# Two small f32 statistics products of a layer-norm, rewritten as bf16 products

## The edit

The mean's product takes bf16 operands: ScalarE writes the scaled row 32 of `ps[6]` into row 32 of `mB` (zeroed once in the setup), and a product with `sel`, a 128 x 128 matrix whose row 32 is ones and whose other rows are zero, spreads it. The joined squares are divided by 4096 and split on VectorE into a rounded bf16 value and its bf16 remainder, which lie in the room of `acc[0]`; two bf16 products with ones sum both into one PSUM tile. In the first half of a pass that tile is `ps[1]` instead of `ps[7]`, so that this product no longer waits for the copy to `mB`, and it is issued one step earlier. GpSimd starts the next half's sums once the products have read `acc[0]`.

```diff
@@ setup, vector
                         V.memset(auxb[:, :], 0.0).then_inc(v_zero, 1)
+                        ch.count(V.memset(mB[:, :], 0.0))
@@ setup, sync
-                nc.sync.dma_start(out=invn[:, :], in_=invnd.ap()).then_inc(d_invn, 16)
@@ vector
+        def hilo(i):
+            return acc[0][:, 256 * i:256 * i + 256].bitcast(BF16)
@@ add_square, add_square_x: the waits for pe_ex before the first sum go
@@ join_squares
-                V.tensor_add(acc[1][:, :], acc[1][:, :], acc[0][:, :]).then_inc(v_ex, 1)
+                own(V.tensor_add(acc[1][:, :], acc[1][:, :], acc[0][:, :]), last=False)
+                self_done()
+                own(V.tensor_scalar_mul(hilo(0), acc[1][:, :], 1.0 / D4), last=False)
+                self_done()
+                V.scalar_tensor_tensor(hilo(1), acc[1][:, :], 1.0 / D4, hilo(0), OP.mult, OP.subtract).then_inc(v_ex, 1)
@@ vector_main, start
+            V.tensor_copy(sel[:, :], grid(eyeb, 32, (0, 128))).then_inc(v_hl, 1)
@@ scalar
+            def chain_row(h):
+                S.wait_ge(pe_st, 16 * (h + 1))
+                if h:
+                    S.wait_ge(v_cen[(h - 1) % 2], 16 * ((h + 1) // 2))
+                S.activation(mB[32:33, :], ps[6][32:33, :], AF.Copy, scale=1.0 / D4).then_inc(a_row, 1)
             def chain_ex(h):
-                S.copy(stat[64:96, :], ps[7][64:96, :]).then_inc(a_st, 1)
+                S.copy(stat[64:96, :], ps[7 if h % 2 else 1][64:96, :]).then_inc(a_st, 1)
             def chain_mean(h):
-                if h:
-                    S.wait_ge(v_cen[(h - 1) % 2], 16 * ((h + 1) // 2))
@@ scalar, order of the first half's statistics
                     elif c == 1:
+                        chain_row(h0)
                         chain_stat(h0)
                     elif c == 3:
                         chain_mean(h0)
-                    elif c == 5:
+                    elif c == 4:
                         chain_ex(h0)
@@ scalar, order of the second half's statistics
                 for i in range(4, 6):
                     square_x(h1, i)
+                chain_row(h1)
+                for i in range(6, 8):
+                    square_x(h1, i)
                 chain_mean(h1)
-                for i in range(6, NXS):
+                for i in range(8, NXS):
@@ tensor
             def chain_mean(h):
-                T.wait_ge(a_st, 2 * h + 1)
+                T.wait_ge(a_row, h + 1)
...
-                mm(ps[7][:, :], invn[32:33, :], stat[32:33, :], True, True).then_inc(pe_bc, 1)
+                mm(ps[7][:, :], sel[:, :], mB[:, :], True, True).then_inc(pe_bc, 1)
             def chain_ex(h):
-                T.wait_ge(a_mB, h + 1)
+                if h % 2:
+                    T.wait_ge(a_mB, h + 1)
+                elif h:
+                    wait_out(0, 7, 1)
                 T.wait_ge(v_ex, h + 1)
-                mm(ps[7][:, :], invn[:, :], acc[1][:, :], h % 2 == 0, True).then_inc(pe_ex, 1)
+                o = ps[7 if h % 2 else 1][:, :]
+                mm(o, onesb[:, :], hilo(0), h % 2 == 0, False)
+                mm(o, onesb[:, :], hilo(1), False, True).then_inc(pe_ex, 1)
@@ tensor, order
-                    elif c == 4:
+                    elif c == 3:
                         chain_ex(h0)
...
-                ffn(p, 0, 1, (1, 0))
+                ffn(p, 0, 1, first4)
                 chain_mean(h1)
-                ffn(p, 0, 1, (2, 3))
@@ gpsimd, add_squares
-                            G.wait_ge(v_ex, h)
+                            G.wait_ge(pe_ex, h)
```

More of the change, by code:

```diff
@@ L62, in build_nc @@
     onesd = dti("ones", [128, 128])
-    invnd = dti("invn", [128, 128])
     out_d = dti("o", [4 * TT, D4], F32, kind="ExternalOutput")
@@ L94, in build_nc @@
         eyef = sb("eyef", [128, 128], F32)
-        invn = sb("invn_sb", [128, 128], F32)
+        sel = sb("sel", [128, 128], BF16)
         onesb = sb("onesb", [128, 128], BF16)
@@ L106, in build_nc @@
         v1e, vcol, rs8, nb8 = (ln2c[:, 8 * i:8 * i + 8] for i in range(4))
-        d_small, d_vc, d_e1, d_e2, d_mask, d_tri, d_ones, d_invn, d_eyeb, d_onesb, d_cat = (
-            sem(n) for n in ("d_small", "d_vc", "d_e1", "d_e2", "d_mask", "d_tri", "d_ones", "d_invn", "d_eyeb", "d_onesb", "d_cat"))
+        d_small, d_vc, d_e1, d_e2, d_mask, d_tri, d_ones, d_eyeb, d_onesb, d_cat = (
+            sem(n) for n in ("d_small", "d_vc", "d_e1", "d_e2", "d_mask", "d_tri", "d_ones", "d_eyeb", "d_onesb", "d_cat"))
         d_u = [[sem(f"d_u{h}{q}") for q in range(4)] for h in range(4)]
@@ L122, in build_nc @@
             sem(n) for n in ("a_cv", "a_sp", "a_sd", "a_cs", "a_st", "a_mB", "a_s", "a_e", "a_aux", "a_ev", "a_l2", "a_tn"))
+        a_row, v_hl = sem("a_row"), sem("v_hl")
         g_sp, a_sx, v_sx, pe_sx = sem("g_sp"), sem("a_sx"), sem("v_sx"), sem("pe_sx")
@@ L442, in add_square @@
                 if i == 0:
-                    if h:
-                        V.wait_ge(pe_ex, h)
                     V.tensor_copy(acc[1][:, :], sqd[:, :]).then_inc(v_sd, 1)
@@ L848, in chain_mean @@
             def chain_mean(h):
-                T.wait_ge(a_st, 2 * h + 1)
+                T.wait_ge(a_row, h + 1)
                 if h == 0:
-                    T.wait_ge(d_invn, 16)
+                    T.wait_ge(v_hl, 1)
                     T.wait_ge(a_cs, 1)
@@ L1115, in _host_prep @@
     common = dict(w64=Wh.reshape(64, 128 * 2048), cat=cat, lora_bias=lora_bias, small=small, VcT=VcT,
-                  eye128=np.eye(128, dtype=f32), E2=E2, levels=levels, causal=causal, ones=np.ones((128, 128), dtype=f32),
-                  invn=np.full((128, 128), 1.0 / D4, dtype=f32))
+                  eye128=np.eye(128, dtype=f32), E2=E2, levels=levels, causal=causal, ones=np.ones((128, 128), dtype=f32))
     in_maps = []
```

## What the kernel has to compute

```python
x = u                                    # (2, 8192, 4096): 16384 sequences of length 4096
x = layernorm(x + s4(x))                 # s4: causal convolution along the 4096 axis, + D*x
base = x @ W.T + b                       # 4096 x 4096
gates = softmax(x @ Wr.T)                # 4 experts
lora = sum_e gates[e]*2 * (x @ A[e].T) @ Bm[e].T      # rank 8
x = layernorm(x + base + lora)
# layernorm: (x - mean) / sqrt(var + 1e-5), over the 4096 features of a row
```

## Where the time went without the edit

| | |
|---|---|
| median of 3 executions | 1128.15 us (1127.44 to 1128.24) |
| the profiled execution | 1127.94 us, span 1126.9 us (cores 1125.4 to 1126.9) |
| TensorE matmul busy | 1096.6 us, 97% |
| VectorE, ScalarE, GpSimd busy | 337.4, 226.3, 163.8 us |
| granted TensorE clock, mean | 0.996 |
| chain that ended last | 89% TensorE, 5% VectorE, 3% issue, 2% ScalarE, 1% GpSimd |

### Its profile

The page is one execution under the profiler, slowest core; times in us unless marked ns, Lnnn a source line. Parts: engine busy times, 40 slices in busy tenths (PEclk is TensorE's granted clock), DMA queues, the critical chain, the costliest instruction groups (busy, mean ns, idle before and its releaser), DMA issues.

```text
span 1126.9 us, 14131 instructions; the slowest of 8 cores (1125.4 to 1126.9 us)
## 1 busy us (share of the span) xinstructions
PE 1096.6 (97%) x5092; PEld 507.4 (45%) x5092; DVE 337.4 (30%) x641; ACT 226.3 (20%) x437; POOL 163.8 (15%) x227
## 2 busy tenths in 40 slices
PE   7899999999999999999999999999999999999995
PEld 7544444444444444444443434444444444444442
DVE  4688722020202020201059874303030303030343
ACT  2465401010101010101057540101010101010243
POOL 4145110000000000000045511000000000000000
PEclk9999999999999999999999999999999999999998
DMA  8997046444444444444159705976565656564098
GB/s 139 169 170 131 2 62 111 79 71 77 73 77 75 75 77 75 76 75 77 19 79 170 128 1 143 204 124 126 98 114 112 111 115 107 119 105 103 15 294 289
DMA packets 37171, 120.19 MB, mean 107 GB/s; under 512 B 4880, under 2 KB 6128, under 8 KB 35056
## 3 DMA queue, kind: packets, MB, share of 16 engines
q0 software_dynamic: 22192, 84.82, 46.6%
q1 hardware_dynamic: 14912, 34.47, 9.4%
HBM read 170.53 MB, written 33.55 MB: 181 GB/s over the span
## 4 chain that ended last, share of the span: by engine, by line
PE 89%; DVE 5%; issue 3%; ACT 2%; POOL 1%; DMA 0%; DVEq 0%; SPq 0%; ACTq 0%; POOLq 0%
PE ps L777 86%; PE ps L314 2%; DVE acc L459 1%; DVE R L436 1%; POOL acc L1022 1%; ACT sqd L654 1%; DVE R L477 1%; DVE R L431 0%; DVE acc L448 0%; DMA e_sb<-E 0%; ACT sqp L647 0%; ACT sqp L666 0%; DVE band L272 0%; ACT carry L640 0%; PE ps L881 0%
## 5 line engine op out<-in xcount | busy, mean ns | idle before, releaser
L777 PE MATMUL ps<-wr,R 128*128 128x512 bf16 x3136 | 694.0, 379 | 0.0
L777 PEld LDWEIGHTS ps<-wr,R 128*128 128x128 bf16 x3136 | 306.4, 98 | 370.7 <-issue 2.7
L532 DVE BATCH_NORM_STATS2 bnbuf<-scr 128x6 f32<-128x512 bf16 x128 | 88.2, 693 | 604.8 <-ACT scr L767 604.6
L767 ACT CAST scr<-ps 128x512 bf16<-128x512 f32 x128 | 75.0, 586 | 750.2 <-PE ps L777 750.2
L777 PE MATMUL ps<-R 128*128 128x512 bf16 x960 | 215.4, 379 | 0.0
L777 PEld LDWEIGHTS ps<-R 128*128 128x128 bf16 x960 | 94.0, 98 | 113.2
L998 POOL DMA_DIRECT2D wr<-w x98 | 52.4, 542 | 573.8 <-PE ps L777 571.7
L1022 POOL TENSOR_TENSOR acc<-acc,sqp 128x512 f32<-128x512 f32 x56 | 73.9, 1320 | 58.9 <-ACT sqp L647 57.6
L547 DVE TENSOR_SCALAR R<-scr,bnagg,ln2c 128x512 f32<-128x512 bf16 x64 | 33.0, 541 | 75.3 <-DMA o<-R 75.1
L777 PE MATMUL ps<-R,band0b 128*128 128x512 bf16 x128 | 48.0, 379 | 1.8 <-DVE R L436 1.5
L431 DVE CAST R<-ps 128x512 bf16<-128x512 f32 x64 | 43.8, 685 | 10.2 <-PE ps L777 10.0
(11 more groups left out here) (170 smaller groups left out, 397.3 us busy)
## 6 DMA issues: line engine op xcount, KB each, us to landing
wr<-w POOLq DMA_DIRECT2D x98, 512.0 KB, 6.3
R<-u POOLq DMA_DIRECT2D x16, 1024.0 KB, 32.1
o<-R SPq DMA_DIRECT2D x64, 256.0 KB, 7.5
R<-w POOLq DMA_DIRECT2D x30, 512.0 KB, 7.5
o<-R SPq DMA_DIRECT2D x20, 512.0 KB, 5.4
o<-wr SPq DMA_DIRECT2D x12, 512.0 KB, 5.5
masks<-levels SPq DMA_DIRECT2D x1, 512.0 KB, 5.4
auxb<-lora_bias POOLq DMA_DIRECT2D x15, 34.0 KB, 7.1
```

Source lines behind the costliest of these rows:

```text
L532: V.bn_stats(bnbuf[:, tb * 48 + os * 6:tb * 48 + os * 6 + 6], scr_of(tb, os)).then_inc(v_bn, 1)
L767: S.copy(scr_of(tb, os), ps[tb][:, :]).then_inc(a_ev, 1)
L777: return T.matmul(out, lhsT, rhs, start=start, stop=stop)
```

## Expected

The prediction took TensorE to bound nearly the whole kernel; per pass, 1.0 us in the first half and 0.43 us in the second made 1.4 us, over two passes 2.8 us, giving 1125.3 us, range 1123.0 to 1127.6.

## On the chip

New time over old: 0.9974, so close to no change.

| | before | after |
|---|---|---|
| median | 1127.73 us | 1125.70 us |
| ratio after / before, 95% interval | | 0.9974 (0.9967 to 0.9981) |
| the profiled execution | 1127.94 us, span 1126.9 us | 1125.80 us, span 1124.7 us |
| TensorE matmul busy | 1096.6 us, 97% | 1094.3 us, 97% |
| VectorE busy | 337.4 us | 341.4 us |

The kernel became faster, by 2.0 us by the medians and by 2.9 us by the ratio (0.0026 of 1127.7). The ratio leaves out executions in which a whole die ran at a lower clock. The lines answering to the earlier trace rows come from the timeline of the slowest core, core 5, with start, duration, engine, line and operation. Line 468 is the join, lines 470 and 472 are the split into value and remainder.

The account below looks back on a forecast made before the run.

Parts of the forecast that it names:

- Each bf16 product costs 0.21 us, the mean gives back 0.84 and the squares 0.43 us: On TensorE, four halves: the mean becomes one bf16 product, the squares two, each further one 0.21 us; 5.1 us in all.
- I count 1.0 us in the first half of a pass: Convolution: of 1.27 us saved on TensorE, 1.0 us counts, as VectorE's added operations, an estimated 1.2 us, must fit into gaps.
- In the second half the squares keep their 0.43 us: Second half of a pass: the product of the squares comes behind TensorE's waits for ScalarE's squares and keeps its 0.43 us.
- Reaching that wait earlier gains nothing, so the mean's 0.84 us is lost: Second half: TensorE waits for ScalarE's squares anyway, 0.42 us before one product, so the mean's 0.84 us gains nothing.
- The sum: Whole kernel: two passes of 1.4 us each, 2.8 us gained, giving 1125.3 us.

## Afterwards

### Why the prediction was right, and where it was not

The main cause of the measured gain is the shorter stay of the two products on TensorE: 1.27 us in the first half of each pass and 0.43 us in the second, 3.4 us in all. With waits that went as well the gain was 5.4 us on a core without a fall of the clock, and two falls took back 3.4 us of it on the core that ended last. Counted from the start of each pass's convolution, TensorE started the first square of the second half 2.5 us sooner in the first pass and 1.8 us in the second on that core. A fall of the clock, of 1.7 us (16 products in 5.30 instead of 3.61 us), then came in each pass. With the first three products of the squares moved 1.72 us later, which takes away nearly all of the wait and with it the falls, the same change took 1118.47 us instead of 1125.70.

- **"Each bf16 product costs 0.21 us, the mean gives back 0.84 and the squares 0.43 us": right.** They held TensorE for 0.21 and 0.43 us, against 1.05 and 0.86 us before. The Trainium skill, page "FP8 and Floating Point Precision", section "TensorE Precision Notes", counts four passes for a true f32 product; the trace agrees, as 0.86 us is four times 0.215 us, half of the 0.43 us that two bf16 products take.
- **"I count 1.0 us in the first half of a pass": the size was wrong.** It measured 2.5 us in the first pass and 1.8 us in the second. The products gave their full 1.27 us there. The join and the split took 1.94 us of VectorE from the join's start to the next eviction, where the join alone had taken 0.61 us (81.40 to 82.01 us before); these 1.33 us, forecast as 1.2, fitted into its idle time, and no wait for an eviction shows on TensorE there. The further 0.5 to 1.2 us were waits that went as well. TensorE starts the mean 0.4 us sooner, counted from the start of each pass's convolution; with the mean alone as bf16 it starts as before, with the squares alone as before in the first pass and 0.3 us sooner in the second. One wait of 0.44 us for VectorE late in the first pass's convolution is gone and the next fell from 0.62 to 0.44 us. The same happened to both with the squares alone, and not with the mean alone; what shortened these waits was not isolated.
- **"In the second half the squares keep their 0.43 us": right.** Another 0.34 us came in the first pass from a wait for VectorE ahead of the gates' transposes, which the profile of before showed and the sum left out. On a core without a fall, the start of the last transposes in the second pass moved up by 5.4 us, counted from the start of the convolution, where the sum had 2.8.
- **"Reaching that wait earlier gains nothing, so the mean's 0.84 us is lost": this step failed.** The wait did take up the 0.84 us, as forecast, but it was not free. TensorE's wait ahead of the first square grew from none that the profile shows to 0.94 us, and behind it the granted clock went from 2.4 to 1.2 GHz on five of eight cores, in both passes, at 1.7 us each time. That the wait does it was shown from both sides: the kernel before, with the squares' products 1.72 us earlier and nothing else, waits 1.82 us and has falls in 10 of 16 passes (two on each of the eight cores); the full change with the wait nearly gone has none. The page "TensorE: Matmul & The Clock Gate" of the Trainium skill, section "What's actually happening", says that the low clock is the default, that activity lifts it, and that there are two states, 1.2 and 2.4 GHz; the trace agrees, as the stretches are at 0.50 and at 1.00, and the clock rises again while the large products run.
- **The sum.** The forecast of 1125.3 us lay 0.4 us from the measured median by luck, because two errors cancelled: a gain of 5.4 us counted as 2.8, and two falls worth 3.4 us not counted at all.

The two parts nearly add up where the clock stays up. The mean alone brought the kernel to 1125.97 us, with spans about 2 us shorter; the squares alone to 1126.23 us, with spans about 3 us shorter; a core of the full change without falls is 5 to 7 us shorter. The 0.4 us at the start of the mean came in the first pass only with both.

### What to carry to other kernels

When work is taken from an engine ahead of a wait, the saved time goes into that wait; where the engine is TensorE, look at its granted clock right behind the wait, core by core, before calling the saving merely lost. A profile in which some cores end 4 us sooner than others at a higher mean clock points at this, even where the mean clocks differ by only 0.003. The cure here was to move independent products ahead of the wait, worth 6 to 7 us, more than the change itself; about half of that was the falls, the rest the waits.

### What the runs showed of the hardware

- Passes with a fall, counted by the first wait of the group of squares, whose later waits were alike (about 0.84 us together): none of 16 where no wait shows (the squares alone as bf16), none of 16 after 0.74 us (the mean alone), 10 of 16 after 0.94 to 0.99 us (the change), 5 of 16 after 1.60 us (the mean alone, squares 0.86 us earlier), 10 of 16 after 1.82 us (the kernel before, squares 1.72 us earlier). So a longer wait did not mean more falls, and cores with equal waits differed in one execution; no length of the wait is shown to be the limit, and what decides it was not found.
- A fall that lay wholly on dense products cost 1.7 us: 5.30 for 3.61 us with 16 products, 6.17 for 4.48 us with 20, 7.03 for 5.34 us with 24. One that began while TensorE still waited between the squares cost less: in the second pass of the kernel before with the squares 1.72 us earlier, the first square to the fourth took 8.10 us on core 4, where the clock fell, and 6.99 us on core 1, where it did not.
